# Per-head output projection folded into the value weights of a macaron transformer kernel

## The chip, the cores and the metric

The kernel runs on the 8 cores of one Trainium2 chip, each core on its own 4 of the 32 samples, with no traffic between cores. Each core has TensorE (PE in the rows; its weight loads are PEld), VectorE (DVE), ScalarE (ACT), GpSimd (POOL) and SyncE (SP), which issues the transfers. The metric is the device time in microseconds of the slowest core.

## The reference

x is 32 samples of 256 tokens by 128 channels. Six sublayers follow one another, each on the layer norm of x and added to x:

```python
x = x + 0.5 * _L0_ffn_ref(_layernorm(x), ...)
x = x + _L0_attn_ref(_layernorm(x), ...)
x = x + 0.5 * _L0_ffn_ref(_layernorm(x), ...)
x = x + 0.5 * _L1_ffn_ref(_layernorm(x), ...)
x = x + _L1_attn_ref(_layernorm(x), ...)
x = x + 0.5 * _L1_ffn_ref(_layernorm(x), ...)
```

The fifth is the heavy one and the one that changes: 16 heads of 64.

```python
qkv = (x @ W_qkv + b_qkv).reshape(b, s, 3, H, D)
q, k, v = (qkv[:, :, 0], qkv[:, :, 1], qkv[:, :, 2])
k = k + pos_enc[None, :, None, :]
scores = jnp.einsum('bqhd,bkhd->bhqk', q, k) / scale
attn = jax.nn.softmax(scores, axis=-1)
out = jnp.einsum('bhqk,bkhd->bqhd', attn, v)
return out.reshape(b, s, H * D) @ W_out + b_out
```

The first attention is single-headed with width 128. `_L0_ffn_ref` is a gated feed-forward with a token shift, `_L1_ffn_ref` one product with a ternary weight and a bias.

## The kernel before, in words

**Layout.** A core holds x for its samples as 128 partitions by J = 2 tokens by 128 channels (`x`, L93). Sublayers 1 to 4 and the norm of the fifth are "layers" of a chain per sample: `ffn_layer` (L433), `attn0_layer` (L519), `ffn_layer`, `tern_layer` (L634), `split_layer` (L679), which leaves the turned normed x as a high and a low part (`x_hi`, `x_lo`, 256 columns). The four chains run side by side in banks given by `CHAIN_BANKS` (L417): sample 3 uses bank 5 for its first `AWAY` = 2 layers and bank 7 afterwards.

**The heavy attention.** Work goes by pairs of heads, eight pairs per sample, 32 in all (`Pair`, L63; n counts all pairs, pr those of a sample, par is the even or odd head). For a pair TensorE projects keys and queries (`project`, L1031), ScalarE and VectorE split them in high and low parts, SyncE copies them to the other half of the partitions ("place again"), TensorE multiplies for the row maxima into bank 2 (`row_max`, L1046), VectorE reduces them, TensorE turns them, SyncE writes them as an extra row of the queries ("place maxima"), TensorE makes the scores (`scores`, L1067; banks 4 and 5), ScalarE takes the exponential into `p1` (L1198), and `weigh` (L1084) multiplies it with the values. A row of `v1` is 64 values and ones up to VW = 96 columns, so column 64 of the result is the denominator; both heads of a pair lie in bank 6 (`o_pair`, L1027). `norm` (L1249, VectorE) takes the reciprocal (L1252) and divides both heads into `o1` (L1255).

**Around it, in bank 3.** `misc` handles, in a fixed list of uses (`MISC_USES`, L740): the values of 8 heads and half the tokens (four parts per sample, three matmuls of 512 columns, L1143 to L1145, copied to `v1` by ScalarE, L1210); the turns of `o1` (four per sample, four transposes, L1152, copied to `o1T`, L1215); the output projection (`output`, L1100: 16 matmuls per sample, eight accumulated for each token half, L1102), whose sum VectorE adds to x (L1284) before the statistics of the last norm; and the last ternary layer (turn L408, product L1171, update L1291, store). The last sample's outputs run in banks 0 and 1 in three pieces (`LAST_OUTPUT`, L747), the last one behind the last weighing. Before that sample's ternary turn TensorE does 25 dummy transposes (`KEEP_WARM`, L1166). Sixteen more stand at the very start (L226).

**The weights.** W_qkv comes in one transfer (L195) into `w1_raw`, which shares its memory with `o1` and `o1T`; six pieces of 512 columns are split into high (ScalarE, L330) and low parts (GpSimd or, for two of them, VectorE, L337). The value bias goes through W_out once (`bv_rows_pe`, L356) into `bout_b`, which GpSimd adds to x in the fifth layer (L401).

**The order.** Each engine runs its queue strictly in order, and the queues are written by a planner at build time (L926 to L1016): a list scheduler that goes through all steps with assumed durations (`PART_US`, the plans), delays between engines (`HOP`, `CHAIN`, `PLACED`), start times (`STARTS`, `LOADED`), and for each chain a `RANK` and a `LEAD`; a pair's step is ranked by pair number plus `STAGE`. What is not ready on the chip when its turn comes holds up everything behind it on that engine. Key and query parts are kept for eight pairs, so projections and maxima can run that far ahead of the scores.

Of the kernel before, what the change touches and what calls it, by code (L numbers as in the profile page):

```python
# [18 lines left out]
F32 = mybir.dt.float32  # L19
F32R = mybir.dt.float32r  # L20
# [7 lines left out]
P = 128  # L28
# [4 lines left out]
G = 2  # L33
HG = H // G
PG = PAIRS // G
VW = 96
# [8 lines left out]
STARTS = (0.43, 5.54, 6.28, 9.22)  # L45
FIRST_WEIGHTS, LOADED = 4.3, (8.0, 9.0, 22.0, 18.5, 8.0)
HOP, CHAIN, PLACED = 0.401, 0.466, 1.108
LEAD, SLACK = (1.61, 0.25, 0.0, 0.18, 2.66, 0.16, 2.42, 0.02, 0.11), 0.33
RANK = (-1, -1, 3, 1, 10, 8, -1, 24, 12)
NEVER = 1e6  # L50
DVE_PIECES = (2, 3)
NORM, UPDATE = "dve", "dve"
AWAY = 2
SIDE = True

# [23 lines left out]
def macaron_kernel(nc, x_in, w_qkv0, w_proj0, b_proj0, W_r, W_k, W_v, mu_r, mu_k,  # L79
                   W_qkv1, b_qkv1, W_out1, b_out1, w_tern, alpha, bias_tern, pos_t, x_out):  # L80
    ctx = ExitStack()
    with ctx:
# [43 lines left out]
        wv_hi, wv_lo = sb("wv_hi", [P, HD], F32R), sb("wv_lo", [P, HD], F32R)  # L126
# [14 lines left out]
        p1 = sb("p1", [P, 2, 2, J, S])  # L141
        rden1 = sb("rden1", [P, 2, 2, J])

        outputs = sb("outputs", [P, 4 * HD])
        o1 = outputs[:, 0:J * HD].rearrange("p (j h d) -> p j h d", j=J, h=H)
        o1T = outputs[:, J * HD:J * HD + PAIRS * S].rearrange("p (i t) -> p i t", i=PAIRS)
        w1_raw = outputs[:, 0:3 * HD]
# [9 lines left out]
        def in_order(ap):  # L157
# [7 lines left out]
                          "btern_ready bqkv_T_ready bqk_ready bv_rows_ready bout_ready "  # L165
# [8 lines left out]
        MU_BANK, FR_BANK, FKV_BANK, ATTN0_BANK, TERN_BANK, BQKV_BANK = 2, 6, 3, 3, 2, 3  # L174
# [97 lines left out]
        def tern_w_pe(pe):  # L272
            pe.wait_ge(u["mu_ready"], 3)
# [43 lines left out]
        PIECES = 3 * HD // PIECE  # L317

        def w1_piece(i):
            cols = slice(i * PIECE, (i + 1) * PIECE)  # L320
            if i < 2 * HD // PIECE:
                return cols, [w[:, :, :].rearrange("p z c -> p (z c)")[:, cols] for w in (wqk_hi, wqk_lo)]
            own = slice(cols.start - 2 * HD, cols.stop - 2 * HD)
            return cols, [w[:, own] for w in (wv_hi, wv_lo)]
# [14 lines left out]

        def v_ones_pool(pool):  # L340
            pool.memset(v1[:, :, :, D:VW], 1.0).then_inc(u["v_ones"], 1)

        def bqkv_pe(pe):

            pe.wait_ge(u["attn0_w_ready"], 2)
# [17 lines left out]
        def bout_dve(dve):  # L363
# [7 lines left out]
        LN_PLAN = (("dve", "stats", 0.4), ("dve", "moments", 0.15), ("pool", "deviation", 0.96),  # L371
                   (NORM, "normalise", 1.15 if NORM == "pool" else 0.6), ("pe", "turn", 0.22))
# [306 lines left out]
        def split_layer(at, q, before):  # L679
# [24 lines left out]
            def pool(eng, step, s):  # L704
# [4 lines left out]
                elif step == "bias":  # L709
                    if s == 0:  # L710
                        eng.wait_ge(u["bout_ready"], 1)
# [730 lines left out]
```

## Time and profile before

| | |
|---|---|
| median of 3 runs | 253.67 us (253.01 to 254.6) |
| profiled execution | 253.59 us |
| its span on the slowest core (core 5) | 251.9 us; the other cores 247.1 to 251.1 |
| mean granted TensorE clock | 0.966 on core 5, 0.972 to 0.979 on the others |
| busy | PE 230.9, PEld 215.2, DVE 157.2, ACT 152.1, POOL 92.3 us |

How to read the rows further down: times are microseconds from the first instruction of that core. A row of busy time by stage has the stage, its length, then the busy time of PE, PEld, DVE, ACT and POOL, each with its number of instructions, the granted clock (1.00 is 2.4 GHz), the share of the transfer engines and GB/s. A row of instructions by line has line, engine, operation, output and input by name, shape and number, then busy time and mean duration in ns, then the engine's idle time before them with its cause. A row of the chain of waits has start, time until the next link, engine, output, line, number. A row of the timeline has start, duration of the merged run, engine, line, operation, number, and the idle time before it. Ends of matmuls are modelled, so durations on PE overlap their successors; start-to-start distances do not.

### The profile page before, as it was taken

The numbers are of one execution on the slowest core, as the hardware profiler recorded it, in microseconds if no ns is written. First come the engines' busy times: TensorE is split into PE (matmuls) and PEld (weight loads), VectorE is DVE, ScalarE is ACT, GpSimd is POOL, SyncE is SP. The second block draws the span as 40 slices with busy tenths as digits, with TensorE's granted clock in tenths as the row PEclk, the third lists the DMA queues.
The fourth block names the chain that finished last, engine by engine and source line by source line (L and its number), as shares of the span: only waits on it lengthen the run. The fifth ranks groups of instructions, "written<-read, shape, count | busy, mean of one in ns | idle before, by whom it ended". The sixth has DMA issues, their size and how long they took to land.

```text
span 251.9 us, 6705 instructions; the slowest of 8 cores (247.1 to 251.9 us)
## 1 busy us (share of the span) xinstructions
PE 230.9 (92%) x1741; PEld 215.2 (85%) x1741; DVE 157.2 (62%) x427; ACT 152.1 (60%) x354; POOL 92.3 (37%) x145
## 2 busy tenths in 40 slices
PE   6688794799899999999999999999999999999984
PEld 5576683578789899999999999999999999989973
DVE  4684356435897885688865867666686676563121
ACT  5543762137998677756863876786578776443400
POOL 2562663523574643225422424223352233211002
PEclk9999799559999999999999999999999999999999
DMA  4983000001231321112211112321113211200000
GB/s 117 96 222 125 1 1 0 4 0 42 52 78 43 88 49 39 43 46 68 59 43 46 43 45 60 84 49 46 43 45 85 63 46 42 69 19 3 21 3 21
DMA packets 13771, 12.91 MB, mean 51 GB/s; under 512 B 1646, under 2 KB 13608, under 8 KB 13608
## 3 DMA queue, kind: packets, MB, share of 16 engines
q1 hardware_dynamic: 13588, 12.42, 21.2%
q8 instruction: 16, 0.26, 0.4%
q14 instruction: 19, 0.16, 0.2%
q10 hardware_dynamic: 148, 0.07, 0.1%
HBM read 3.49 MB, written 0.52 MB: 16 GB/s over the span
## 4 chain that ended last, share of the span: by engine, by line
PE 74%; DMA 6%; issue 6%; DVE 5%; ACT 3%; SPq 3%; POOL 1%; DVEq 0%; ACTq 0%; POOLq 0%
PE bank L1096 22%; DMA outputs<-in_L_attn_W_qkv 6%; PE bank L1059 6%; PE bank L1102 6%; PE bank L1080 6%; PE bank L1081 5%; PE bank L1152 3%; PE bank L1041 3%; PE bank L1042 3%; PE bank L1043 3%; PE bank L408 2%; PE bank L546 2%; PE bank L1065 1%; PE bank L1143 1%; PE bank L450 1%
## 5 line engine op out<-in xcount | busy, mean ns | idle before, releaser
L1331 POOL TENSOR_TENSOR qk_parts<-k_sum,qk_parts 64x256 fp32r<-64x256 f32 x64 | 46.9, 734 | 78.9 <-ACT qk_parts L1236 74.1
L1096 PE MATMUL bank<-v,p 128*128 128x96 f32 x512 | 65.5, 273 | 0.3 <-ACT p L1198 0.2
L1096 PEld LDWEIGHTS bank<-v,p 128*128 128x128 f32 x512 | 62.0, 191 | 2.0 <-issue 1.6
L1263 DVE TENSOR_REDUCE nm<-bank 128x2 f32<-128x512 f32 x64 | 44.0, 688 | 23.5 <-PE bank L1059 23.0
L1198 ACT ACTIVATE p<-bank 128x512 f32<-128x512 f32 x64 | 35.3, 595 | 19.9 <-PE bank L1081 19.0
L1302 DVE SCALAR_TENSOR_TENSOR qk_parts<-bank,bqkv,qk_parts 64x256 fp32r<-64x256 f32 x64 | 30.7, 480 | 6.6 <-ACT qk_parts L1244 5.0
L1244 ACT ACTIVATE qk_parts<-bank,bqkv 64x256 fp32r<-64x256 f32 x64 | 30.0, 469 | 7.7 <-PE bank L1043 6.4
L1080 PE MATMUL bank<-qk_parts 128*128 128x256 f32 x128 | 33.5, 294 | 0.2
L1081 PE MATMUL bank<-qk_parts 128*128 128x256 f32 x128 | 32.0, 282 | 0.0
L1059 PE MATMUL bank<-qk_parts 128*128 128x256 f32 x128 | 29.3, 310 | 0.8 <-DVE nm L1263 0.8
L1236 ACT CAST qk_parts<-k_sum 64x256 fp32r<-64x256 f32 x64 | 25.8, 404 | 2.6 <-DVE k_sum L1315 0.8
L1080 PEld LDWEIGHTS bank<-qk_parts 128*128 128x128 f32 x128 | 24.2, 189 | 1.5 <-issue 0.9
L388 POOL TENSOR_SCALAR var_eps<-moments 128x2 f32<-128x2 f32 x24 | 5.6, 232 | 53.0 <-DVE moments L383 52.3
L1081 PEld LDWEIGHTS bank<-qk_parts 128*128 128x128 f32 x128 | 24.4, 190 | 0.2
L1059 PEld LDWEIGHTS bank<-qk_parts 128*128 128x128 f32 x128 | 19.7, 191 | 1.9 <-issue 1.4
L1041 PE MATMUL bank<-x_hi,wqk_hi 128*128 128x256 f32 x64 | 20.2, 315 | 0.1
L1315 DVE SCALAR_TENSOR_TENSOR k_sum<-bank,bqkv,pos 128x256 f32<-128x256 f32 x32 | 15.3, 479 | 6.5 <-PE bank L1043 6.2
L395 DVE TENSOR_SCALAR xn<-x,moments,rstd 128x128 f32<-128x128 f32 x48 | 15.3, 366 | 6.2 <-POOL rstd L390 6.0
L390 POOL TENSOR_TENSOR rstd<-var_eps,minus_half 128x2 f32<-128x2 f32 x24 | 17.0, 708 | 3.6 <-POOL var_eps L388 0.2
L1042 PE MATMUL bank<-x_lo,wqk_hi 128*128 128x256 f32 x64 | 18.2, 285 | 0.0
L1043 PE MATMUL bank<-x_hi,wqk_lo 128*128 128x256 f32 x64 | 18.1, 284 | 0.0
L1215 ACT COPY outputs<-bank 128x512 f32<-128x512 f32 x16 | 9.3, 584 | 13.8 <-PE bank L1152 13.7
(136 smaller groups left out, 410.6 us busy)
## 6 DMA issues: line engine op xcount, KB each, us to landing
qk_parts<-qk_parts SPq DMA_DIRECT2D x64, 128.0 KB, 2.5
outputs<-in_L_attn_W_qkv SPq DMA_DIRECT2D x1, 1536.0 KB, 16.2
qk_parts<-m_rows SPq DMA_DIRECT2D x64, 1.0 KB
wout<-in_L_attn_W_out SPq DMA_DIRECT2D x1, 512.0 KB
out<-x SPq DMA_DIRECT2D x4, 128.0 KB, 1.8
x<-in_x SPq DMA_DIRECT2D x1, 384.0 KB, 5.4
w_raw<-in_L_attn_w_qkv SPq DMA_DIRECT2D x1, 192.0 KB, 4.8
x<-in_x SPq DMA_DIRECT2D x1, 128.0 KB, 2.1
```

What stands on the lines that cost most here:

```text
L1041: eng.matmul(out, wqk_hi[:, z, cols], x_hi[:, t.b, :], start=True, stop=False)
L1042: eng.matmul(out, wqk_hi[:, z, cols], x_lo[:, t.b, :], start=False, stop=False)
L1059: mm = eng.matmul(halves(MAX_BANK, S)[:, j, :], q_twice[:, par, t.pr, j * P:(j + 1) * P], k_parts[:, par, t.pr, :], start=True, stop=True)
L1080: eng.matmul(out, k_parts[:, par, t.pr, keys], q_twice[:, par, t.pr, :], start=True, stop=False)
L1081: mm = eng.matmul(out, k_ones[:, par, t.pr, keys], q_rest[:, par, t.pr, :], start=False, stop=True)
L1096: mm = eng.matmul(o_pair()[:, par, j, :], p1[:, t.slot, par, c, j * P:(j + 1) * P], v1[:, c, 2 * t.pr + par, :], start=(c == 0), stop=(c = ...
L1198: eng.activation(p1[:, t.slot, par, :, :], halves(S_BANK[par], S), ACT.Exp, scale=ATTN1_SCALE).then_inc(q["exp_ready"], 1)
L1236: eng.copy(k_ones[r, par, t.pr, :], k_sum[r, t.slot, :]).then_inc(q["k_hi_ready"], 1)
L1244: eng.activation(q_twice[r, par, t.pr, :], banks[Q_BANK][r, 0:S], ACT.Identity, bias=bqk[r, 0, t.pr:t.pr + 1]).then_inc(q["q_hi_ready"], 1)
L1263: eng.tensor_reduce(nm1[:, t.slot, par * J:(par + 1) * J], halves(MAX_BANK, S), AX_X, ALU.max, negate=True).then_inc(q["max_ready"], 1)
L1302: eng.scalar_tensor_tensor(out=q_rest[r, par, t.pr, :], in0=banks[Q_BANK][r, 0:S], scalar=bqk[r, 0, t.pr:t.pr + 1], in1=q_twice[r, par, t. ...
L1331: eng.tensor_tensor(k_parts[r, par, t.pr, :], k_sum[r, t.slot, :], k_ones[r, par, t.pr, :].bitcast(F32), ALU.subtract).then_inc(q["k_lo_re ...
```

## The change

The output projection is moved into the value weights. For each head, W_v (128 x 64) times its 64 rows of W_out gives a 128 x 128 weight `wvo`, made once per core: W_v is turned (eight transposes in two halves), 16 products with 64 rows of contraction run in four groups of four heads, ScalarE copies each group's high part and VectorE subtracts the low part, all in bank 3 (`vo_*`). The high and low splits of the old value weights go away, and with them two of six pieces.

A head's values now are 128 wide with one column of ones: VW = 129. A values part covers four heads instead of eight, so there are eight parts per sample instead of four. Weighing gives a head's contribution to the output, undivided, with the denominator in column 128. Two heads no longer fit in one bank: before pair 8 both use bank 6 in turn, and `weigh` waits for the reader of the other head; from pair 8 on the odd head has bank 7, once all chains have left it.

`norm`, the turns with their copies, the output projection and its update are gone. VectorE divides the even head and adds it to x in one instruction per token half. For the odd head of pairs 0 to 6 VectorE only takes the reciprocal, ScalarE divides into `o_odd`, and GpSimd adds that to `odd_sum`, which begins with the output bias (so the fifth layer's addition of it to x goes away); the odd head of pair 7 is done by VectorE like an even one. `finish` then adds `odd_sum` to x and takes the statistics. The last norm and ternary layer of a sample stand in the planner's list about two pairs earlier than before.

TensorE gets dummy transposes in front of every planned step that follows a planned gap of over 0.4 us, until the first row maxima: 0.247 of the rest of the gap at 0.11 us each. `AWAY` is 3. The setup of the ternary weights and of the key and query biases moves to bank 3 and is chained behind one another. `w1_raw` has its own memory, shared with `p1`. All planner constants and most assumed durations are new; delays are now given by engine. Three of the four remaining weight pieces are subtracted by VectorE.

```diff
-G = 2
+G = 4
-VW = 96
+VW = C + 1
...
-RANK = (-1, -1, 3, 1, 10, 8, -1, 24, 12)
+RANK = (-1, -1, -1, 1, -1, 2, -1, 3, 0, 16)
-DVE_PIECES = (2, 3)
+DVE_PIECES = (0, 2, 3, 4, 5)
+WARM_GAP, WARM_SHARE = 0.4, 0.247
-AWAY = 2
+AWAY = 3
+APART_FROM = 8
...
+        def vo_turn_pe(half):
+            def run(pe):
+                pe.wait_ge(u["attn1_w_loaded"], 16)
+                if half:
+                    pe.wait_ge(u["vo_T"], half)
+                else:
+                    pe.wait_ge(u["bout_ready"], 1)
+                for i in range(HALF_PAIRS):
+                    at = 2 * HD + (half * HALF_PAIRS + i) * P
+                    mm = pe.transpose(banks[VO_BANK][:, i * P:(i + 1) * P], w1_raw[:, at:at + P], ident[:, :])
+                mm.then_inc(u["vo_turned"], 1)
...
+        def vo_pe(i):
+            def run(pe):
+                half, par = divmod(i, 2)
+                r = slice(par * D, (par + 1) * D)
+                pe.wait_ge(u["attn1_b_loaded"], 16 * 4)
+                pe.wait_ge(u["vo_T"], 2)
+                if i:
+                    pe.wait_ge(u["vo_lo"], i)
+                for k in range(HALF_PAIRS):
+                    mm = pe.matmul(banks[VO_BANK][:, k * P:(k + 1) * P], wvT[r, half * HALF_PAIRS + k, :],
+                                   wout[r, half * HALF_PAIRS + k, :], start=True, stop=True)
+                mm.then_inc(u["vo_ready"], 1)
...
+        for k, (begin, s, layer, step) in enumerate(chain_steps["pe"]):
+            seen = seen or (s >= LOOP and step == "maxima 0")
+            if k and not seen and begin - at > WARM_GAP:
+                warm[k] = int((begin - at - WARM_GAP) * WARM_SHARE / 0.11)
+            at = begin + pe_us[k]
...
             def weigh(t, par):
...
-                if par == 0:
-                    if t.pr % PG == 0:
-                        eng.wait_ge(q["v_copied"], t.b * VG + J * (t.pr // PG + 1))
-                    wait(eng, q["o_copied"], t.n)
+                if par == 0 and t.pr % PG == 0:
+                    eng.wait_ge(q["v_copied"], t.b * VG + J * (t.pr // PG + 1))
+                if apart(t):
+                    if t.n == APART_FROM and par == 1:
+                        eng.wait_ge(s_e["x_lo_ready"], NB)
+                    wait_o_read(eng, t.back(1), par if t.n > APART_FROM else 1)
+                elif par == 0:
+                    wait_o_read(eng, t.back(1), 1)
+                else:
+                    wait_o_read(eng, t, 0)
...
+            def divide_odd(t):
+                eng.wait_ge(q["rden_ready"], 2 * (t.n + 1))
+                k = t.n - t.b
+                wait(eng, q["odd_added"], k - 1)
+                for j in range(J):
+                    eng.activation(o_odd[:, k % 2, j, :], o_head(t, 1)[:, j, 0:C], ACT.Copy,
+                                   scale=rden1[:, t.slot, 1, j:j + 1]).then_inc(q["odd_divided"], 1)
...
+            def divide(t, par):
+                eng.wait_ge(q["pv_ready"], 2 * t.n + par + 1)
+                if par:
+                    wait(eng, q["odd_divided"], J * (t.n - t.b - 1))
+                eng.reciprocal(rden1[:, t.slot, par, :], o_head(t, par)[:, :, C]).then_inc(q["rden_ready"], 1)
+                if not on_dve(t, par):
+                    return
+                eng.wait_ge(q["rden_ready"], 2 * t.n + par + 1)
+                wait(eng, q["x_added"], added(t.n - 1) + J * par)
+                for j in range(J):
+                    eng.scalar_tensor_tensor(out=x[:, t.b, j, :], in0=o_head(t, par)[:, j, 0:C],
+                                             scalar=rden1[:, t.slot, par, j:j + 1], in1=x[:, t.b, j, :],
+                                             op0=ALU.mult, op1=ALU.add).then_inc(q["x_added"], 1)
+            def finish(b):
+                eng.wait_ge(q["odd_added"], (PAIRS - 1) * (b + 1))
+                eng.wait_ge(q["x_added"], added((b + 1) * PAIRS - 1))
+                eng.tensor_tensor(x[:, b], x[:, b], odd_sum[:, b % 2], ALU.add).then_inc(q["updated"], 1)
...
+                elif name == "add odd":
+                    k = t.n - t.b
+                    eng.wait_ge(q["odd_divided"], J * (k + 1))
...
+                    eng.tensor_tensor(odd_sum[:, t.b % 2], o_odd[:, k % 2],
+                                      odd_sum[:, t.b % 2] if t.pr else bout_b[:, :].unsqueeze(1).to_broadcast([P, J, C]),
+                                      ALU.add).then_inc(q["odd_added"], 1)
```

## Rows read from the trace of the kernel before

**Rows 1.** Busy time by stage, core 5 (slowest).

```profile
42.00:59.00 17.00, 13.55 (x52) 11.20 (x53) 8.16 (x31) 5.63 (x17) 5.79 (x10) 0.60 0.00 1
59.00:80.00 21.00, 19.18 (x131) 16.78 (x130) 18.11 (x54) 18.70 (x47) 12.57 (x21) 1.00 0.27 64
80.00:121.00 41.00, 40.70 (x333) 38.66 (x332) 31.25 (x84) 28.48 (x67) 17.69 (x27) 1.00 0.22 54
121.00:220.00 99.00, 99.00 (x825) 96.04 (x824) 67.42 (x153) 68.50 (x152) 31.74 (x45) 1.00 0.22 54
220.00:240.40 20.40, 19.57 (x166) 18.67 (x165) 7.72 (x21) 8.10 (x17) 1.65 (x3) 1.00 0.06 16
240.40:251.90 11.50, 6.86 (x55) 5.97 (x54) 2.88 (x11) 0.96 (x2) 1.65 (x3) 1.00 0.04 13
```

**Rows 2.** Busy time by stage: one sample, tern projection to tern projection.

```profile
153.46:195.04 41.58, 41.58 (x347) 40.44 (x347) 28.42 (x65) 29.46 (x65) 13.32 (x19) 1.00 0.23 56
```

**Rows 3.** Instructions by line: the weighing.

```profile
L1096 PE MATMUL bank<-v,p 128*128 128x96 f32 x512 | 65.5, 273 | 0.3 <-ACT p L1198 0.2
```

**Rows 4.** Chain of waits: outputs, weighing, turn.

```profile
134.84 1.78 PE bank L1102 x16
138.64 0.87 PE bank L1096 x8
139.51 0.44 PE bank L1152 x4
...
240.36 1.37 PE bank L1102 x12
```

**Rows 5.** Timeline of TensorE: one values part, and what follows it.

```profile
167.74 0.39 PE L1143 MATMUL bank<-wv_hi,x_hi 128*128 128x512 f32 x1
...
168.44 1.03 PE L1096 MATMUL bank<-v,p 128*128 128x96 f32 x8
```

**Rows 6.** Timeline of the tail, all engines.

```profile
238.43 1.92 PE L1096 MATMUL bank<-v,p 128*128 128x96 f32 x16
...
240.53 0.18 DVE L1252 RECIPROCAL rden<-bank 128x4 f32<-128x4 f32 x1 [3.70 <-PE bank L1096]
240.89 0.43 DVE L1255 TENSOR_TENSOR outputs<-bank,rden 128x256 f32<-128x256 f32 x1 [0.17 <-DVE rden L1252]
...
244.21 2.89 PE L1166 MATMUL bank<-ident 128*128 128x128 f32 x25
...
245.09 0.37 DVE L383 BATCH_NORM_AGGREGATE moments<-stats 128x2 f32<-128x6 f32 x2
```

**Rows 7.** Chain of waits: the first attention's scores, twice.

```profile
48.90 2.04 PE bank L546 x4
...
63.40 1.10 PE bank L546 x4
```

**Rows 8.** Instructions by line: VectorE, ScalarE, GpSimd.

```profile
L1302 DVE SCALAR_TENSOR_TENSOR qk_parts<-bank,bqkv,qk_parts 64x256 fp32r<-64x256 f32 x64 | 30.7, 480 | 6.6 <-ACT qk_parts L1244 5.0 <-issue 0.3
...
L1210 ACT COPY v<-bank 128x512 f32<-128x512 f32 x16 | 9.3, 582 | 3.5 <-PE bank L1145 2.1 <-PE bank L1096 1.2
...
L401 POOL TENSOR_TENSOR x<-x,btern_b 128x256 f32<-128x256 f32 x8 | 5.9, 733 | 7.5 <-DVE xn L395 6.9 <-POOL qk_parts L1331 0.6
...
L599 ACT ACTIVATE work<-bank,rden 128x128 f32<-128x128 f32 x8 | 2.5, 362 | 1.3 <-DVE rden L616 1.2
...
L306 DVE SCALAR_TENSOR_TENSOR wT<-bank,tern,tern_neg 128x128 f32<-128x128 f32 x1 | 0.4, 351 | 0.1
```

**Rows 9.** Timeline of VectorE: updates of layers, first and ninth reciprocal.

```profile
73.60 0.41 DVE L620 TENSOR_TENSOR x<-x,bank 128x256 f32<-128x256 f32 x1
...
82.03 0.17 DVE L1252 RECIPROCAL rden<-bank 128x4 f32<-128x4 f32 x1
...
108.33 0.42 DVE L506 TENSOR_TENSOR x<-x,work 128x256 f32<-128x256 f32 x1
...
124.24 0.17 DVE L1252 RECIPROCAL rden<-bank 128x4 f32<-128x4 f32 x1
```

More of the change, by code:

```diff
@@ new lines, in macaron_kernel @@
+        PART_US = {("pe", "maxima"): 0.236, ("pe", "weigh"): 0.9, ("pe", "scores"): 0.475, ("pe", "keys"): 0.354,
+                   ("pe", "queries"): 0.354, ("pe", "turn"): 0.11,
+                   ("act", "exp"): 0.59, ("act", "turned"): 0.27, ("act", "split"): 0.86, ("act", "misc"): 0.59,
+                   ("dve", "rest"): 0.96, ("dve", "maxima"): 0.69, ("dve", "even"): 0.9, ("dve", "odd"): 0.15, ("act", "divide"): 0.6, ("pool", "add"): 0.75,
+                   ("dve", "finish"): 1.3, ("dve", "sums"): 0.48,
+                   ("dve", "normalise"): 0.72, ("dve", "tern"): 0.42,
+                   ("pool", "rest"): 1.6, ("pool", "deviation"): 1.05, ("pool", "bias"): 0.75, ("sp", "place"): 0.9,
@@ L834, in misc_freed @@
             if before is None:
-                return max(ended.get((0, END), NEVER), ended.get((BIASES, 0), NEVER)) + HOP
-            if before[0] == "output" and before[1] != OUT_LAST:
-                return 0.0
-            return misc_done("act" if before[0] in ("values", "turn", "tern turn") else "dve", before)
+                return ended.get((VO, VO_GROUPS), NEVER) + HOPS["dve"]
+            return misc_done("dve" if before[0] == "tern project" else "act", before)
         def misc_ready(engine, t, place):
-            use, last = misc_use(t, place), last_output(t, place)
@@ L850, in misc_ready @@
-            if engine == "dve" and what == "tern project":
-                return max(misc_done("pe", use), done("pool", "bias", t.n - 1))
+                return max(misc_done("pe", (what, part, b)), done("pe", "weigh odd", (b - 1) * PAIRS + (part // J + 1) * PG - 1))
+            if engine == "dve":
+                return max(misc_done("pe", (what, part, b)), done("pool", "bias", t.n - 1))
             if engine != "pe":
-                return misc_done("pe", use)
+                return misc_done("pe", (what, part, b))
@@ L926, in macaron_kernel @@
-        ATTN0_W, TERN_W, SPLITS, BIASES, ZEROS = range(NB, NB + 5)
+                free_at = odd_done(n - 1) if apart(t) else done("dve", "even", n)
+                if n == APART_FROM:
+                    free_at = max(free_at, *(ended.get((s, END), NEVER) + HOPS["dve"] for s in range(NB)))
+                return max(done("act", "exp 1", n), free_at)
+            if name == "even":
+                return done("pe", "weigh even", n)
+            if name == "odd":
+                return done("pe", "weigh odd", n)
@@ L978, in could_begin @@
                 begin = max(begin, FIRST_WEIGHTS)
-            for chain, at, us in after.get((s, layer, step), ()):
-                begin = max(begin, ended.get((chain, at), NEVER) + us)
+            for chain, at in after.get((s, layer, step), ()):
+                begin = max(begin, ended.get((chain, at), NEVER) + HOPS["dve"])
             return begin
```

463 lines of the change are left out of this document (208 added, 255 removed).

## Prediction

> **What bounds the kernel now.** I read the busy time by stage first. The reader is to see in [rows 1] one engine that is full and a front that is not. From 80 to 220 us TensorE is busy 139.7 of 140 us at a granted clock of 1.00, while VectorE and ScalarE are busy about 70% there. Before 59 us it is idle in gaps, and its clock is low: from 42 to 59 the granted clock is 0.60, a mixture of its two levels. From 59 to 80 three engines are nearly full at once (TensorE 19.18, VectorE 18.11, ScalarE 18.70 of 21 us). After 240.4 the last sample's chain runs, 11.5 us long. One sample of eight pairs takes 41.58 us in the full stage, and TensorE is busy in all of it [rows 2]. So in the middle an edit is worth what it takes off TensorE's queue; in front and behind it is worth what it does to the chain of waits.
>
> The sums are made against the profiled execution: 253.59 us, 251.9 of it span on the slowest core. That is 0.08 us below the median of the runs, so nothing is corrected for it. About 1% (2.5 us) is what a measurement of this kernel can tell from no change.
>
> **TensorE's work, part by part.** Each float32 matmul of this kernel is issued as two instructions: the weighing has 512 rows for 256 matmuls [rows 3]. What matters in a full queue is the distance from start to start, which the chain of waits gives [rows 4]: 16 output instructions of 128 columns in 1.78 us, 0.111 us each; 8 weighing instructions of 96 columns in 0.87, 0.109 each; a turn of four transposes 0.44. The three matmuls of one values part go from 167.74 to 168.44, 0.70 us [rows 5].
> Removed: 128 output instructions x 0.111 = 14.2 us and 16 turns x 0.44 = 7.0, together 21.2. Of these the last 12 and 8 output instructions and the last turn, 20 x 0.111 + 0.44 = 2.7 us, lie behind the last weighing (the 12 start at 240.36 [rows 4]) and belong to the tail; 18.5 come out of the full stage.
> Added: 16 more values parts x 0.70 = 11.2 us. The weighing goes from 96 to 129 columns. No row has 129. From below it costs nothing (96 columns, 0.109); the nearest row above, 128 columns, has 0.111, and two 128-column pieces would be 0.222. Since 32 more columns cost 0.002, I take 0.112: 512 x 0.0033 = 1.7 us. The far end, +58 us, is kept as a case below.
> Net before the last weighing: -18.5 + 11.2 + 1.7 = **-5.6 us**. Per sample 41.58 - 3.6 - 1.8 + 2.8 + 0.4 = 39.4 us.
>
> **The tail.** The last weighing ends at 240.35 (238.43 + 1.92), the last moments at 245.46 [rows 6]; behind them nothing changes. In the 5.11 us between stand the division, the last turn, its copy, the last outputs and the update. Now: 0.18 to the reciprocal and 0.36 from it to the next VectorE instruction (240.53 to 240.89 [rows 6]), two multiply-adds into x at 0.35 or a little less, 0.1, and 1.3 for update, statistics and moments: 2.6 us. **-2.5 us**.
> Just before, the outputs filled TensorE while the last pair's maxima travelled and its exponentials ran; 19.57 of 20.40 us were busy there [rows 1]. Without that filler I expect 1.0 us more idle time, between 0 and 2.7 (two output pieces of 12 instructions, 1.37 each [rows 4]): **+1.0**. The last norm and ternary layer of the other samples move up by two pairs, transfers included; they are the same instructions, and I count the move as nothing.
>
> **The front: early dummy transposes.** They are put into the planned gaps of TensorE until the first row maxima, about a quarter of each gap beyond 0.4 us. The row that shows what is at stake: the four score instructions of the first attention took 2.04 us at 48.90, where the clock was low, and 1.10 at 63.40, where it was full [rows 7]. With a mean of 0.60, four fifths of the 17 us were at the lower level; 13.55 x 0.8 = 10.8 us busy at half speed is 5.4 us lost at most, and the chain of waits runs mostly through TensorE there. The dummies, and the 4.4 us of new weight products that fall in the same stretch, raise its activity. I take **-3.0**, between 0 and -5.4.
> The Trainium skill ("TensorE: Matmul & The Clock Gate", Part 4: PE-mode transpose) speaks against this part: it says that transposes do not count as activity for the clock in the way that matmuls do. The trace doesn't bear it out in the tail: 25 dummy transposes take 2.89 us, 0.116 each [rows 6], and the granted clock stays at 1.00 through 240.4 to 251.9 [rows 1]. By the rule the -3.0 would go to 0 and the time to the first rival's.
>
> **The front: the folded weights.** Added on TensorE: 8 transposes (0.9 us) and 16 products of two instructions (3.6), together 4.4. On ScalarE: six copies of 512 wide at 0.58 [rows 8], 3.5, less two casts of the old value weights. On VectorE: four subtractions, each between 0.43 (256 columns, 240.89 in [rows 6]) and twice that, about 2.9 in all. They run in one bank, one after another: two halves of 1.2, four groups of about 3 us, some 14 us. What hides them is the stretch from 42 to 59, where TensorE has 3.5 us free even at half speed, ScalarE 11.4 and VectorE 8.8; they are due before the first weighing. W_out and W_qkv are loaded as before; SyncE gets no new transfer. TensorE's queue waits for each group's subtraction, and behind that wait stand the samples' own steps: uncovered, it is the whole 4.4 us, since 59 to 80 has no room. I take **+0.5**, between 0 and 4.4. The planner's new durations and ranks reorder all of this stretch; I can't work the order out from rows and count it as nothing, between -3 and +3, some half of the 5.3 us that TensorE is idle from 42 to 80 [rows 1].
>
> **VectorE, ScalarE, GpSimd.** Per sample VectorE gets 8 reciprocals of 0.18 and 18 multiply-adds of 0.35 (a PSUM operand with 128 columns [rows 8]) for 8 divisions of 0.43, so 28.4 [rows 2] + 1.4 + 6.3 - 3.4 = 32.7 of 39.4 us, 83%. ScalarE swaps four turn copies for four values copies of the same width and gets 14 divisions of 0.36 [rows 8]: 29.5 + 5.0 = 34.5, 88%. GpSimd gets 28 additions of 0.73 [rows 8] and was 32% busy from 121 to 220; they hide. So none becomes the bound by its sum, but queues at 83 and 88% answer later.
> Where that shows is the bank. 129 x 4 columns don't fit in one bank, so for the first eight pairs the odd head waits until VectorE has read the even one, and the next even head until ScalarE has read the odd one. From rows: weighing 0.9, then 0.18 + 0.36 + 0.65 and some 0.2 back, again 0.9, then 0.18 + 0.2 + 0.2 + 0.65 + 0.2: about 5.0 us a pair with every engine at hand. The pairs went at (124.24 - 82.03)/8 = 5.28 us before [rows 9], and TensorE's share would now be about 5.5 (sample 1 has eight values parts). Behind TensorE's waiting instruction stand the maxima, scores and projections of later pairs. Half a microsecond is the slack. The new last step of a sample on VectorE waits for GpSimd's last addition, with the reductions of later pairs behind it; GpSimd has the time.
> Also, the first pair's odd scores now wait for the fourth sample's second feed-forward update, not its attention update: 108.33 before against 73.60, with the first division at 82.03 [rows 9]. So that sample must be brought forward by some 25 us, which its rank does, and the first weighing may start some us later while maxima and values fill in. Together **+2.5**, between 0 and +8. From pair 8 on even and odd have a bank each and the wait is gone.
>
> **Sum.** -5.6 - 2.5 + 1.0 - 3.0 + 0.5 + 2.5 = -7.1: 253.6 - 7.1 = **246.5 us**. Its own range is 242 to 251.
>
> **The rivals.**
> *The clock isn't won* (or the dummies do nothing to it): without the -3.0 it is 249.5; if the weight products are uncovered as well, 253.4. For it: TensorE's gaps there are waits for other engines, which no dummy shortens. Against: 4.4 us of real matmuls fall there anyway.
> *All of the front is won*: clock -5.4, weights and bank at nothing, no idle time in front of the tail: 253.6 - 5.6 - 2.5 - 5.4 = 240.1. For it: the front is half empty. Against: 59 to 80 is full on three engines.
> *The shared bank becomes the bound of the first eight pairs*, on the slower side. Three hand-overs a pair (VectorE twice, ScalarE once) meet queues whose pieces are up to 1.0 us (two of 0.48 [rows 8]). If each waits 0.8 us the loop is 5.0 + 2.4 = 7.4, 1.9 over TensorE's 5.5, x 8 = 15.2 us: 253.6 - 9.6 (the sum with the bank at nothing) + 15.2 = 259.2. It decides from 9.6/8 = 1.2 us, that is a loop of 6.7, or 0.57 us at each hand-over; below that the gain survives. Against: TensorE can run maxima, projections and values of eight pairs ahead.
> *129 columns cost a second piece*: without the 1.7 and with 58 the sum is 253.6 - 8.8 + 58 = 302.8; nothing in the step from 96 to 128 speaks for it.
>
> **How the numbers follow.** Forecast 0.52; clock not won 0.18 (0.10 of it near 249.5, 0.08 near 253.4); all of the front won 0.13; shared bank 0.15; second piece 0.02. The forecast's case is faster by over 1% (below 251.1) but for 0.02 of it, so faster is 0.50 + 0.10 + 0.13 = 0.73; same is 0.02 + 0.08 + 0.02 of the bank's case just past its point = 0.12; slower 0.13 + 0.02 = 0.15. The range takes in both other fast cases, the uncovered one and the bank's beginning: 239 to 255.
>
> **What would show it.** Right: a stretch between two tern projections of 39 to 40 us with TensorE full; 8 weighing instructions in 0.88 to 0.91 us; 2.5 to 3 us from the last weighing to the last moments; a granted clock near 1.00 between 42 and 59. The bank would show as TensorE idle at the weighing before VectorE's multiply-adds or ScalarE's divisions, in the first eight pairs alone. Wrong: VectorE or ScalarE above 95% in the middle with TensorE below 95%, reciprocals of the first eight pairs over 6.5 us apart, or a first reciprocal later than 85 us.

## The result and the profile after

The changed kernel takes 246.56 us (median; 246.47 to 247.31), the kernel before 253.34 beside it on the same chip. The ratio is 0.9736, with a 95% interval of 0.9687 to 0.9784. The profiled execution took 247.31 us, 6.28 less than that of before; its slowest core (7) has a span of 245.7 us. The forecast was 246.5. Not all of its terms were right, though; the sections below say which. In some executions the cores of one die show a lower granted clock and the time is some per cent longer; the ratios leave such executions out, the medians do not.

Busy time by stage, changed kernel, core 7 (the last row is the stretch before the end of the last weighing):

```profile
42.00:59.00 17.00, 15.94 (x114) 14.21 (x113) 11.67 (x41) 9.76 (x28) 4.40 (x9) 1.00 0.01 1
59.00:80.00 21.00, 18.10 (x118) 15.39 (x116) 18.00 (x59) 16.70 (x41) 13.00 (x22) 1.00 0.22 52
80.00:121.00 41.00, 38.72 (x296) 35.48 (x297) 32.08 (x85) 32.31 (x81) 19.26 (x29) 1.00 0.25 60
121.00:215.00 94.00, 93.44 (x741) 88.56 (x741) 74.52 (x203) 77.52 (x186) 44.55 (x64) 1.00 0.23 56
214.00:236.30 22.30, 18.99 (x145) 17.15 (x144) 9.04 (x30) 10.06 (x26) 4.71 (x7) 1.00 0.08 20
```

Against [rows 1], the granted clock between 42 and 59 us went from 0.60 to 1.00, and TensorE does more than twice the instructions there (114 for 52). It is full from 121 to 215, as before. The new holes are at the end, 3.3 us idle in the last stretch, where [rows 1] had 0.83, and from 80 to 121 (2.3 us idle for 0.3).

Timeline of TensorE, the product of the last ternary layer of the first three samples:

```profile
139.75 0.61 PE L1213 MATMUL bank<-wT,xT 128*128 128x128 f32 x4
...
179.22 0.61 PE L1213 MATMUL bank<-wT,xT 128*128 128x128 f32 x4
...
218.16 0.60 PE L1213 MATMUL bank<-wT,xT 128*128 128x128 f32 x4
```

A sample now takes 39.47 and 38.94 us, against 41.58 [rows 2]; forecast 39.4.

Instructions by line, the weighing, the division on VectorE, the division on ScalarE:

```profile
L1175 PE MATMUL bank<-v,w_raw 128*128 128x129 f32 x512 | 66.8, 277 | 3.2 <-ACT w_raw L1240 1.6 <-DVE x L1305 1.0 <-ACT o_odd L1260 0.5
...
L1305 DVE SCALAR_TENSOR_TENSOR x<-bank,rden,x 128x128 f32<-128x128 f32 x72 | 22.0, 347 | 6.5 <-DVE rden L1299 6.4
...
L1260 ACT ACTIVATE o_odd<-bank,rden 128x128 f32<-128x128 f32 x56 | 17.5, 364 | 3.5 <-DVE rden L1299 2.7
```

The 512 instructions with 129 columns are busy 66.8 us, with 96 columns it was 65.5 [rows 3]: no second piece. VectorE's 0.347 us and ScalarE's 0.364 for one instruction are the durations that the forecast took. The chain of waits has the distance from start to start:

```profile
172.41 0.89 PE bank L1175 x8
...
187.84 1.78 PE bank L1175 x16
```

That is 0.111 us each, where 96 columns had 0.109 [rows 4].

Timeline of VectorE, reciprocals of the first, sixth, seventh and ninth pair's even head:

```profile
84.74 0.17 DVE L1299 RECIPROCAL rden<-bank 128x2 f32<-128x2 f32 x1
...
112.21 0.17 DVE L1299 RECIPROCAL rden<-bank 128x2 f32<-128x2 f32 x1 [0.49 <-PE bank L1175]
...
117.09 0.17 DVE L1299 RECIPROCAL rden<-bank 128x2 f32<-128x2 f32 x1 [0.49 <-PE bank L1175]
...
127.53 0.17 DVE L1299 RECIPROCAL rden<-bank 128x2 f32<-128x2 f32 x1
```

In [rows 9] the first and the ninth stand at 82.03 and 124.24. Those serve both heads of a pair, though, and a reciprocal also waits its turn on VectorE, so the two kernels are compared on TensorE. The first weighing starts at 79.94 there, against 79.62 in the kernel before. Timeline of TensorE, the ninth pair's weighing and the instruction behind it, kernel before, then changed kernel:

```profile
122.15 1.03 PE L1096 MATMUL bank<-v,p 128*128 128x96 f32 x8
...
123.02 0.60 PE L1152 MATMUL bank<-ident,outputs 128*128 128x128 f32 x4
```

```profile
125.70 1.95 PE L1175 MATMUL bank<-v,w_raw 128*128 128x129 f32 x16
127.40 0.48 PE L1132 MATMUL bank<-qk_parts 128*128 128x256 f32 x2
```

So the changed kernel is 0.3 us late at the first weighing and 4.4 us late (127.40 for 123.02) behind the ninth pair's. From there to the end it takes 247.31 - 127.40 = 119.9 us instead of 253.59 - 123.02 = 130.6. All of the gain, and more, comes in the second part.

Timeline of the tail, all engines:

```profile
234.45 2.02 PE L1175 MATMUL bank<-v,w_raw 128*128 128x129 f32 x16 [0.78 <-ACT w_raw L1240]
...
236.65 0.17 DVE L1299 RECIPROCAL rden<-bank 128x2 f32<-128x2 f32 x1
236.99 0.61 DVE L1305 SCALAR_TENSOR_TENSOR x<-bank,rden,x 128x128 f32<-128x128 f32 x2 [0.17 <-DVE rden L1299]
237.70 0.43 DVE L1312 TENSOR_TENSOR x<-x,odd_sum 128x256 f32<-128x256 f32 x1
...
238.64 0.37 DVE L438 BATCH_NORM_AGGREGATE moments<-stats 128x2 f32<-128x6 f32 x2
```

From the end of the last weighing (236.47) to the last moments (239.01) it is 2.54 us; it was 5.11 [rows 6].

Waits of TensorE from 214 to 236.3 (engine, line, what it waited for: total, times, longest):

```profile
PE bank L1175 <- ACT w_raw L1240: 1.3, 2, 0.8
PE bank L1138 <- DVE nm L1320: 1.3, 2, 0.8
PE bank L1175 <- ACT o_odd L1260: 0.5, 1, 0.5
```

These are the last pairs' exponentials, maxima and one division. In the kernel before, output instructions stood between the last pairs' steps, and its waits from 215 to 240.4 come to 0.7 us.

The longest wait of TensorE from 80 to 121:

```profile
PE bank L1175 <- DVE x L1305: 1.0, 2, 0.6
```

This is the sign that the prediction set for the shared bank: the weighing waits for VectorE's multiply-add. It comes to 1.0 us in all.

### The profile page after: what moved, and what is told of

Its sections match the earlier page's. It is cut to its first block, busy times and chain, and to the rows that moved or that the text cites. A ratio compares the mean times of both kernels' runs of the same rounds, so it can differ in the third digit from the quotient of the medians.

```text
span 245.7 us, 6860 instructions; the slowest of 8 cores (242.5 to 245.7 us)
## 1 busy us (share of the span) xinstructions
PE 224.1 (91%) x1644; PEld 205.1 (83%) x1644; DVE 170.9 (70%) x503; ACT 169.2 (69%) x414; POOL 104.3 (42%) x166
## 4 chain that ended last, share of the span: by engine, by line
PE 79%; ACT 7%; issue 6%; DVE 3%; DMA 2%; POOL 0%; SPq 0%; DVEq 0%; ACTq 0%; POOLq 0%
PE bank L1175 23%; PE bank L1132 6%; PE bank L1153 6%; PE bank L1154 5%; PE bank L1201 3%; PE bank L1202 3%; PE bank L1203 3%; PE bank L1114 3%; PE bank L1115 3%; PE bank L1116 3%; PE bank L463 2%; PE bank L505 2%; PE bank L517 2%; PE bank L375 2%; PE bank L511 2%
## 5 line engine op out<-in xcount | busy, mean ns | idle before, releaser
L1175 PE MATMUL bank<-v,w_raw 128*128 128x129 f32 x512 | 66.8, 277 | 3.2 <-ACT w_raw L1240 1.6
L1175 PEld LDWEIGHTS bank<-v,w_raw 128*128 128x128 f32 x512 | 62.1, 191 | 7.0 <-issue 5.9
L1240 ACT ACTIVATE w_raw<-bank 128x512 f32<-128x512 f32 x64 | 35.9, 595 | 16.5 <-PE bank L1154 16.3
L1153 PE MATMUL bank<-qk_parts 128*128 128x256 f32 x128 | 35.3, 305 | 0.2 <-issue 0.2
L1388 POOL TENSOR_TENSOR odd_sum<-o_odd,odd_sum 128x256 f32<-128x256 f32 x24 | 17.5, 727 | 39.4 <-ACT o_odd L1260 38.6
L1154 PE MATMUL bank<-qk_parts 128*128 128x256 f32 x128 | 32.4, 281 | 0.0
L1132 PE MATMUL bank<-qk_parts 128*128 128x256 f32 x128 | 28.3, 302 | 0.6 <-ACT m_rows L1267 0.2
L1305 DVE SCALAR_TENSOR_TENSOR x<-bank,rden,x 128x128 f32<-128x128 f32 x72 | 22.0, 347 | 6.5 <-DVE rden L1299 6.4
L1249 ACT COPY v<-bank 128x512 f32<-128x512 f32 x32 | 18.8, 587 | 4.4 <-PE bank L1203 3.5
L1260 ACT ACTIVATE o_odd<-bank,rden 128x128 f32<-128x128 f32 x56 | 17.5, 364 | 3.5 <-DVE rden L1299 2.7
L1114 PE MATMUL bank<-x_hi,wqk_hi 128*128 128x256 f32 x64 | 19.0, 297 | 0.1
```

Of the source, the lines that this page charges most:

```text
L1114: eng.matmul(out, wqk_hi[:, z, cols], x_hi[:, t.b, :], start=True, stop=False)
L1132: mm = eng.matmul(halves(MAX_BANK, S)[:, j, :], q_twice[:, par, t.pr, j * P:(j + 1) * P], k_parts[:, par, t.pr, :], start=True, stop=True)
L1153: eng.matmul(out, k_parts[:, par, t.pr, keys], q_twice[:, par, t.pr, :], start=True, stop=False)
L1154: mm = eng.matmul(out, k_ones[:, par, t.pr, keys], q_rest[:, par, t.pr, :], start=False, stop=True)
L1175: mm = eng.matmul(o_head(t, par)[:, j, :], p1[:, t.slot, par, c, j * P:(j + 1) * P], v1[:, c, 2 * t.pr + par, :], start=(c == 0), stop=(c ...
L1240: eng.activation(p1[:, t.slot, par, :, :], halves(S_BANK[par], S), ACT.Exp, scale=ATTN1_SCALE).then_inc(q["exp_ready"], 1)
```

## The experiments

Each time is a median; the ratio is to the kernel before, run on the same chip with it, with its 95% interval. The changed kernel stands at 246.8 us in the first set (the kernel before at 252.9), so "more" and "less" below are against 246.8 unless said otherwise. The first set holds the changed kernel again, no dummies, many dummies and the products twice. The others ran on other chips, without the changed kernel beside them, and the kernel before took 252.67 to 254.0 us there; so for these the difference by the ratios, against 0.9755, is given too.

**The changed kernel again.** No edit.

> The changed kernel once more, unaltered, so that the others of this set have it beside them on the same chip: 246 to 248 us, 0.971 to 0.979 of the kernel before.

246.8 us, 0.9755 (0.9729 to 0.9780), as expected.

**Without dummies.**

```diff
-WARM_GAP, WARM_SHARE = 0.4, 0.247
+WARM_GAP, WARM_SHARE = 0.4, 0.0
```

> The changed kernel without its early dummy transposes (7 in its trace, 1.9 us busy in all). Theory: the granted clock is 1.00 from 24 us on because real matmuls now fill the front (the weight products, and the layers of the third and fourth samples that were brought forward); without dummies the clock in 42 to 59 stays at 0.95 or more and the time within 1 us of the unaltered changed kernel. Rival (the step of the prediction that books -3.0 to the dummies): the clock in 42 to 59 falls to 0.60 to 0.85 and the time rises by 2 to 4 us.

246.67 us, 0.9750 (0.9726 to 0.9774). Busy time by stage:

```profile
42.00:59.00 17.00, 15.91 (x114) 14.12 (x112) 11.82 (x42) 10.12 (x28) 4.41 (x9) 1.00 0.01 2
```

The clock stays at 1.00, on all eight cores, and the time is the same. The dummies of the changed kernel do nothing.

**Many dummies in the kernel before.** In front of a step of TensorE, from the ternary weights to the first row maxima:

```diff
+                if name == "pe" and warm.get(k, 0):
+                    eng.wait_ge(u["tern_w_ready"], 1)
+                    for _ in range(warm[k]):
+                        eng.transpose(banks[MU_BANK][:, 0:P], ident[:, :], ident[:, :])
```

with warm[k] = int((gap - 0.4) * 0.9 / 0.11).

> The kernel before with dummy transposes in nine tenths of each planned gap of TensorE beyond 0.4 us, from the ternary weights to the first row maxima (59 in 13 places, some 6.8 us at 0.116 each); nothing else changed. If transposes keep the clock up, the clock in 42 to 59 goes from 0.60 to 0.9 or more, the busy work there shrinks, and the time falls by 1 to 4 us (252.5 to 249.5). If they don't count for the clock, it stays near 0.6 there and the time is the same or up to 3 us more, for the dummies that stand in the way.

250.05 us, 0.9889 (0.9852 to 0.9925): 2.85 less than the kernel before. Busy time by stage:

```profile
42.00:59.00 17.00, 15.20 (x111) 13.46 (x109) 10.48 (x39) 8.78 (x24) 8.21 (x14) 1.00 0.07 16
```

Timeline of TensorE:

```profile
47.60 1.10 PE L546 MATMUL bank<-xT,work 128*128 128x256 f32 x4 [0.88 <-ACT work L585]
...
54.24 0.39 PE L1159 MATMUL bank<-wv_hi,x_hi 128*128 128x512 f32 x1
```

The scores that took 2.04 us [rows 7] take 1.10, and the clock is 1.00, on all eight cores, where it was 0.60 [rows 1]; the first values part starts at 54.24, before at 58.51. Nothing but transposes was added, 59 in all and 33 of them between 42 and 59 us. They keep the clock at its upper level in this stretch, and that is worth 2.9 us here.

**The change's own share of dummies in the kernel before** (0.247 for 0.9: 13 transposes).

> The kernel before with dummy transposes at the change's own share (0.247 of each planned gap beyond 0.4 us: 13 in place of the 59 that gave 2.9 us). If a few transposes are enough to keep the clock up in 42 to 59: -2 to -3 us, clock 0.9 or more there. If it takes the dense filling: clock 0.6 to 0.8 there and 0 to -1 us.

250.53 us (247.82 to 254.30), 0.9848 (0.9750 to 0.9945). The profiled execution is the longest of the four, and the ratio leaves it out; the others take 247.82 to 251.36. Busy time by stage on three cores of the profiled one (2, 6 and 7):

```profile
42.00:59.00 17.00, 13.14 (x86) 11.35 (x86) 11.76 (x42) 9.80 (x27) 8.51 (x15) 1.00 0.07 17
...
42.00:59.00 17.00, 14.15 (x79) 11.99 (x78) 9.43 (x32) 9.03 (x24) 7.09 (x12) 0.80 0.07 17
...
42.00:59.00 17.00, 13.35 (x64) 10.94 (x65) 8.08 (x32) 5.77 (x17) 6.72 (x12) 0.70 0.00 1
```

Five cores have 1.00, the others 0.80, 0.73 and 0.70. In the other three executions the mean granted clock of a core is 0.979 to 1.000 over the whole span. A few transposes help, but not on every core of every execution; how much they give is not settled beyond the interval.

**Weight products twice.**

```diff
-                for k in range(HALF_PAIRS):
+                for k in [k for k in range(HALF_PAIRS) for _ in range(2)]:
```

> The changed kernel with each of the 16 weight products issued twice (the second overwrites the first with the same numbers): +3.6 us of TensorE work between 34 and 55 us. Theory: the products run in gaps of TensorE, so 0 to +1.0 us. Rival (the uncovered end of the term +0.5): the whole 3.6 us or more, since each group's copy and subtraction wait behind it.

250.19 us, 0.9883 (0.9846 to 0.9920): 3.4 more. The theory fell. Timeline of TensorE, the last group and the first values part:

```profile
56.75 2.05 PE L375 MATMUL bank<-wout,v 64*128 64x128 f32 x16
...
62.45 0.39 PE L1201 MATMUL bank<-wvo_hi,x_hi 128*128 128x512 f32 x1
```

In the unaltered changed kernel they start at 53.31 and 58.12. The whole 3.6 us of added products arrives at the first values part (4.3 late) and at the end (3.4).

**One product in four.**

```diff
-                for k in range(HALF_PAIRS):
+                for k in range(1):
```

> The changed kernel with one weight product in each group instead of four: it leaves out 12 of the 16 products (the folded weights of those heads are not computed), -2.7 us of TensorE work in the front. Theory after doubling the products cost 3.4 us: the front of the changed kernel is full on TensorE from 28 to 59 us and every product there is on the path, so the time falls by 2 to 3 us against the unaltered changed kernel's 246.8 (243.8 to 244.8), and the clock stays at 1.00 on the brought-forward layers. Rival (doubling hurt only because each group's copy and subtraction wait behind it in a chain that was just hidden): 0 to -0.7. Second rival (the products keep the clock up): the clock in 42 to 59 falls below 0.9 and the gain is eaten.

244.9 us, 0.9658 (0.9604 to 0.9711): 1.9 less, 2.5 by the ratios, with a clock of 1.00 from 42 to 59 on all eight cores. The first values part starts at 55.73, 2.4 earlier. The products cost nearly their own length (2.7 us left out), and with a quarter of them the clock still stays up.

The longest waits of TensorE from 24 to 59 in the changed kernel:

```profile
PE bank L505 <- ACT xT L523: 1.1, 1, 1.1
PE bank L601 <- ACT work L640: 0.9, 1, 0.9
```

These are steps of the samples' layers. None of the waits listed there is for a copy or a subtraction of the products. So it is TensorE's full queue that the products lengthen, rather than a chain of their own hand-overs.

**Two matmuls in a values part.**

```diff
-                    eng.matmul(out, hi, wvo_lo[:, heads, :].rearrange("p h c -> p (h c)"), start=False, stop=False)
```

> The changed kernel with two matmuls instead of three in each values part: it leaves out the product with the low part of the folded weights, 32 x 0.235 = 7.5 us of TensorE work, 1.9 a sample. Theory: from the ninth pair on TensorE alone sets the pace, so the parts of the third and fourth sample come off in full (-3.8); those of the second run beside eight pairs whose pace is partly the shared bank's loop (4.9 us), those of the first in the crowded front, together 0 to -2: 240.5 to 243.5 us, and a period of 37.3 instead of 39.2 us. Rival (VectorE and ScalarE, at 76 and 82%, bind right behind): less than -1.5. Rival (TensorE sets the pace everywhere): -7 to -7.5.

243.95 us, 0.9614 (0.9569 to 0.9659): 2.9 less, 3.6 by the ratios. Busy time by stage, two samples:

```profile
138.13:177.02 38.89, 37.92 (x304) 35.74 (x302) 30.28 (x81) 32.92 (x79) 18.45 (x26) 1.00 0.25 60
177.02:215.14 38.12, 37.95 (x298) 35.33 (x297) 30.52 (x84) 31.91 (x77) 18.42 (x26) 1.00 0.25 61
```

1.9 us of work gone per sample, but the periods fall by 0.6 and 0.8 only, not to 37.3. TensorE still shows as nearly full; its busy time must hold short waits that the rows don't part from work. So in the middle TensorE sets the pace down to about 38.5 us and something else takes over just below. The longest wait of TensorE from 138 to 215, and the link of the chain of waits in front of it:

```profile
PE bank L1153 <- DMA qk_parts<-m_rows: 0.7, 1, 0.7
```

```profile
160.68 1.57 DMA qk_parts<-m_rows
```

Here the scores wait for the row of maxima, and the chain in front of that transfer runs through SyncE's queue and ScalarE's. That is one place of 0.7 us; what holds the rest was not parted.

**Two banks from the fifth pair on.**

```diff
-APART_FROM = 8
+APART_FROM = 4
```

> The changed kernel with a bank each for even and odd heads from the fifth pair on instead of the ninth; the bank is free of the fourth sample's layers at 97.2 us there, well before the fifth pair's odd weighing. Theory: the shared bank's loop of 4.9 us paces the first eight pairs with TensorE idle 2.3 us in 80 to 121, and half of that comes back: -0.5 to -1.2 us against 246.8. Rival (the first eight pairs are paced by TensorE's own work, and the idle time has other reasons): within 0.3.

247.58 us, 0.9753 (0.9714 to 0.9792): 0.8 more, the same by the ratios, so no gain. Busy time by stage:

```profile
80.00:121.00 41.00, 39.33 (x308) 36.57 (x307) 32.36 (x87) 32.65 (x80) 19.39 (x29) 1.00 0.23 55
...
179.13:218.52 39.39, 38.89 (x307) 36.83 (x306) 29.38 (x82) 31.34 (x77) 18.32 (x26) 1.00 0.25 59
```

Timeline of TensorE, the ninth pair's even weighing:

```profile
121.41 1.05 PE L1175 MATMUL bank<-v,w_raw 128*128 128x129 f32 x8
```

The ninth pair comes 4.3 us earlier than in the unaltered changed kernel (125.70). So the shared bank did pace the fifth to eighth pair. But TensorE spent that time on other steps: it does only 0.6 us more in 80 to 121, and that is given back later, since this period is 39.39 where the unaltered one has 38.94.

**One bank in all pairs** (`APART_FROM = 99`).

> The changed kernel with the even and odd heads in one bank in all 32 pairs. The loop read from the first eight pairs is 4.9 us; TensorE's own pace from the ninth pair on is 39.2/8 = 4.9 us as well. Theory (the one bank costs next to nothing at this pace; giving the fifth to eighth pair two banks had gained nothing): 0 to +2.5 us, a period of 39.2 to 40. Rival (the prediction's slower case: queues of up to 1 us at each hand-over make the loop 6.7 or more): +20 us and a period over 45.

279.53 us, 1.1028 (1.0945 to 1.1112): 33 more, 32 by the ratios, the rival's side. Timeline of VectorE, reciprocals of even heads:

```profile
152.01 0.16 DVE L1299 RECIPROCAL rden<-bank 128x2 f32<-128x2 f32 x1
...
158.17 0.16 DVE L1299 RECIPROCAL rden<-bank 128x2 f32<-128x2 f32 x1
```

Waits of TensorE from 121 to 215:

```profile
PE bank L1175 <- ACT o_odd L1260: 4.8, 8, 1.2
PE bank L1175 <- DVE x L1305: 2.9, 6, 0.6
```

The same loop that runs at 4.88 us in the fifth to eighth pair takes some 6.1 in the middle (127.76 to 170.16 for seven pairs). In the sixth and seventh pair VectorE is idle 0.49 us before the even head's reciprocal; here it comes from other work (no idle time stands in the two rows), so the hand-overs queue, VectorE's multiply-add and ScalarE's division alike. Over 24 pairs, 1.2 us more than 4.9 is 29 of the 33 us. The two waits show 7.7 us of the some 18 that the 15 pairs of this stretch lose by it; the rest was not parted.

**The old gate in the changed kernel.**

```diff
-AWAY = 3
+AWAY = 2
```

> The changed kernel with the gate of the kernel before: the fourth sample uses its own bank for two layers, not three, so its second feed-forward layer waits for the third sample's split, and the first pair's odd scores wait for its attention update only. Theory (the layers of the last samples, brought forward, are what the front's won clock was spent on, and pay back in the full stage): the clock in 42 to 59 drops a little and 1.8 us or more of TensorE work moves back into the full stage: +0.5 to +2.5 us. Rival (the gate holds up the first weighing): the first reciprocal of an odd head comes earlier than 84.5 us and the time falls by 0.5 to 2 us.

252.83 us, 0.9982 (0.9945 to 1.0019): 6.0 more, 5.7 by the ratios, so nearly the whole gain is gone. (The 84.5 us of the expectation is the first even head's reciprocal.) Timeline of VectorE, the first reciprocal, and the fourth sample's second feed-forward update:

```profile
82.11 0.16 DVE L1299 RECIPROCAL rden<-bank 128x2 f32<-128x2 f32 x1
...
98.37 0.41 DVE L561 TENSOR_TENSOR x<-x,work 128x256 f32<-128x256 f32 x1
```

Busy time by stage:

```profile
80.00:121.00 41.00, 37.71 (x287) 34.74 (x288) 31.68 (x87) 31.06 (x77) 19.25 (x29) 1.00 0.20 48
121.00:215.00 94.00, 91.49 (x714) 85.88 (x714) 70.33 (x193) 72.26 (x177) 41.44 (x60) 1.00 0.23 55
```

Both expectations meet here. The first reciprocal does come earlier, by 2.6 us, and the first weighing on TensorE by 1.7 (78.28 for 79.94): with the new gate it is held up. But the fourth sample's update comes at 98.37 instead of 74.44 and its split at 117.16 instead of 97.24. That work now lies in the stage of the pairs, and TensorE idles 5.8 us from 80 to 215 instead of 2.8. The theory's size (0.5 to 2.5) was too small. The planner's constants were fitted to the new gate, so part of the 6 us may be theirs.

**The new gate in the kernel before.**

```diff
-AWAY = 2
+AWAY = 3
```

> The kernel before with the new gate alone: its fourth sample keeps its own bank for three layers, and the first pair's odd scores wait for its second feed-forward update. In the changed kernel the old gate cost 6 us (252.8 against 246.8). Theory: the gate itself carries most of the change, in either kernel: the kernel before falls by 2 to 5 us (0.980 to 0.992), with its fourth sample's second feed-forward update before 90 us instead of 108.3 and less TensorE work behind. Rival (the gate pays only where the front's clock is up and the order is planned for it; in the kernel before the first weighing is simply held up): between 1 us faster and 4 us slower.

256.91 us, 1.0142 (1.0073 to 1.0212): 4.2 more than the kernel before. The rival holds, at the slow end of its range. The first reciprocal comes at 94.47 instead of 82.03 [rows 9], since the fourth sample's second feed-forward update is at 88.68; the gate alone only waits.

**The third sample's old rank, no dummies.**

```diff
-RANK = (-1, -1, -1, 1, -1, 2, -1, 3, 0, 16)
+RANK = (-1, -1, 3, 1, -1, 2, -1, 3, 0, 16)
```

> The changed kernel with the third sample's rank as in the kernel before (3, so behind the first pairs' early steps) and without dummy transposes; the weight products stay. It tells what holds the clock up between 42 and 59 us, since the dummies did not. Theory (the layers of the third and fourth sample that run between the first two samples' steps hold it): the third sample's first layers run later, TensorE has longer gaps there, and the clock in 42 to 59 falls to 0.6 to 0.9; with the layers falling into the full stage the time is 3 to 10 us above 246.8. Rival (the weight products alone hold it): clock 0.95 or more in 42 to 59, and the time rises only by what the later layers cost.

256.8 us, 1.0112 (1.0064 to 1.0161): 10 more, 9 by the ratios. Busy time by stage on cores 0, 1 and 6:

```profile
42.00:59.00 17.00, 15.32 (x105) 13.24 (x105) 11.36 (x35) 11.07 (x31) 5.87 (x11) 1.00 0.07 17
42.00:59.00 17.00, 15.32 (x82) 12.78 (x81) 9.09 (x26) 8.19 (x25) 4.01 (x7) 0.80 0.00 1
...
42.00:59.00 17.00, 14.69 (x87) 12.37 (x85) 10.13 (x31) 8.15 (x25) 5.40 (x10) 0.90 0.01 2
```

The clock is below 1.00 on six cores (0.80 to 0.93) and 1.00 on two. So the order that brings the layers forward has a part in it: with the old rank the clock is no longer safe. What keeps it above the 0.60 to 0.80 that the eight cores of the kernel before show there was not parted further; the weight products, which stay, are a candidate that was not tried by itself. The first reciprocal comes at 90.92 instead of 84.74, behind the gate: that is 6 of the 10 us.

## Why the prediction came out right, point by point

**TensorE's work, -5.6: right.** The weighing is 0.89 for eight instructions by start-to-start, as worked out, and the period came within 0.5 us of 39.4. One sentence went too far: that in the middle an edit is worth what it takes off TensorE's queue. It held for this change and fails for the next one (two matmuls in a values part: 0.7 of 1.9 us a sample).

**The tail, -2.5: right** (-2.6, 5.11 to 2.54 us).

**No filler before the tail, +1.0: mis-sized.** It measured +2.5 (idle time 0.83 to 3.31 us), near the upper bound given, 2.7. The missing output pieces leave the last pairs' chain of maxima, exponential and weighing uncovered.

**The early dummies, -3.0: the wrong cause, at a size that fits.** The clock went to 1.00 as forecast, and with the clock alone the kernel before gains 2.9 us; in the changed kernel its worth was not measured by itself. But there removing the dummies changes nothing. The part names the other carrier only beside them, the weight products in the same stretch; the trace of after shows real matmuls in those gaps, the brought-forward layers above all (114 instructions for 52), and the rank experiment shows that their order counts. The rival "the dummies do nothing" was right about the dummies and wrong about the time. On the Trainium skill ("TensorE: Matmul & The Clock Gate", Part 4: PE-mode transpose): its rule that transposes don't count for the clock as matmuls do is not borne out; 59 transposes in the gaps of the kernel before, 33 of them between 42 and 59 us, took the granted clock of that stretch from 0.60 to 1.00.

**The folded weights, +0.5: mis-sized.** The products alone cost some 2.5 to 3.4 us (doubled: +3.4 for 3.6 us of work; 12 of the 16 left out: -1.9 to -2.5, so 2.5 to 3.3 for all). The step that failed is "what hides them is the stretch from 42 to 59, where TensorE has 3.5 us free". It was counted in the kernel before; the same change fills that room with other samples' layers (15.94 of 17 us busy), so there was nothing left to hide in.

**The shared bank and the gate, +2.5: too dear.** The terms of the loop add up to 4.6 us, not to the 5.0 that the prediction states; it runs at 4.88 where it is undisturbed. The first eight pairs stand 5.35 us apart (127.53 - 84.74 over 8) as against 5.28 [rows 9]. The bank does pace the later ones of them, but TensorE has other work to do meanwhile, so two banks from the fifth pair on bring the ninth pair forward and win nothing. The rival's mechanism is real all the same: in one bank throughout, the loop is 6.1 us and the kernel loses 33. What kept it out is that only the first eight pairs share, and that VectorE is free there when a weighing of the sixth and seventh pair ends. The new gate makes the first reciprocal 2.6 us later than the old one does, as feared ("some us later"), and repays it: without it, in an order fitted to it, the kernel is 6 us slower.

**The order of the front, counted as nothing.** The prediction gave the planner's new order nothing, between -3 and +3. It is worth more than that: with the third sample's old rank the kernel takes 9 to 10 us more, with the old gate 6. How much of the measured gain is the new order's alone was not parted, since the new order was not run without the folded weights.

**The sum.** Behind the ninth pair's weighing the changed kernel has done seven more values parts (4.9 us), the turns and products (4.4) and wider weighing (0.4), less three turns of `o1` (1.3): 8.4 us. It has also done some 2 us more of later pairs' projections, maxima and scores. These are estimates from the rows and from counts of instructions up to that point. It is 4.4 us late there. So the front gave back some 6 us, through the clock, the filled gaps and the order together, where the forecast's terms give back 4.4 (3.0 for the clock, 3.9 of the 4.4 hidden, less 2.5). From there on it gains 10.7, some 2.4 less than promised: the forecast's 7.1, the 4.0 by which its terms are late there (8.4 - 4.4), and the 2 of work done ahead. Of that, 1.5 is the drain. Errors of both signs cancelled: the time was right within 0.1 us, the terms only within 1 to 3, so the last digit is luck.

**What beats both kernels.** The kernel with two matmuls in a values part takes 243.95 us, 0.9614 of the kernel before; it computes the values without the folded weights' low part.

## What to carry to other kernels

Count the room that is to hide new work in the kernel after the change, not before: a change that also pulls work forward spends that room. When an edit has a helper beside it (here dummies for the clock), ask what else in the edit does the helper's job; removing the helper costs one constant. A gate that holds up the first step of a long stage can pay if what it waits for would otherwise run inside that stage, but only with an order that brings that work forward: here it was worth 6 us with the new order and cost 4.2 with the old.

## What the runs showed of the hardware

The granted clock of a thinly filled stretch differs from core to core in the same execution: in the kernel before it is 0.60 to 0.80 over the eight cores between 42 and 59 us, with the thin filling 0.70 to 1.00. In the changed kernel it is 1.00 on every core there. Its runs also lie closer together, 246.38 to 247.10 us in six, against 247.82 to 254.30 in the four with the thin filling; that the one follows from the other was not tried. A matmul of 129 float32 columns starts 0.111 us after the one before, no more than one of 128.
